# A graph network with a routed FFN: the bias of one node layer and one edge pass is written into the accumulation bank by ScalarE

## The chip, the cores and the metric

One core of a Trainium2 chip. The time is the device time of one execution in microseconds, the median over runs; lower is better.

## The reference

50,000 nodes with 256 features (fp32), 25,000 edges sorted by destination. Three graph convolutions run on the layer-normalised nodes, with a residual, then a routed FFN works on the node rows with the largest routing weights:

```python
# gnn: src, dst with one self loop per node; norm = deg^-1/2[src] * deg^-1/2[dst]
def _gcn_layer(x, src, dst, norm, W, b, n_nodes):
    h = x @ W
    msg = h[src] * norm[:, None]
    out = jax.ops.segment_sum(msg, dst, num_segments=n_nodes)
    return out + b
# x1 = gelu(layer(ln(x), W1, b1)); x2 = gelu(layer(x1, W2, b2)); x = x + layer(x2, W3, b3)
# ffn on ln(x): weights = ln(x) @ wr + br; the best N/2-1 rows:
#   y = (gelu(row @ w1 + fb1) @ w2 + fb2) * weight; the rest stays
# x = x + ffn
```

The biases b1, b2, b3 have 256 values each, one per output feature.

## The kernel before

It works in stages, each a block in which all engines run their own instruction lists and meet only by semaphores:

1. **Set-up** (to about 50 us): edges are loaded and checked for order, weights are split into a high and a low part (`w_hi`, `w_lo`, float32r), and the biases go into `bias_mix` (row 0 the high part, row 1 the low part, all other rows zero). A product of `two_ones` (two rows of ones) with `bias_mix` therefore puts the bias on all 128 partitions.
2. **Node pass** (about 50 to 1355 us): 196 groups of 256 nodes. For each group the three layers run as if a node had no incoming edge: normalise, transpose, split into high and low (`high` L637 on ScalarE, `low` L746 on VectorE), multiply (`multiply(l)`, L597 and `three_passes` L394 to L396), gelu. The layers are staggered: each engine's list holds for iteration i the stages with a lag, so that `multiply(0)`, `multiply(1)`, `multiply(2)` work on groups i-4, i-6 and i-8. Each layer has one bank, `pM[l]`, of 512 columns (two rows of 256 per partition). For layer 3, `residual` (L753, VectorE, lag 9) adds the bank to `xin`; `multiply(2)` of a group waits for the residual of the group before (`x2_done`), which frees the bank. ScalarE's list per iteration is high(0), high(1), high(2), normalise, gelu(0), finish, gelu(1). GpSimd takes a power for the layer norm (`L537`, 1.0 us) in each iteration and issues gathers and scatters of single columns in between (L513, L522, L530), four in most iterations; VectorE's `scales` (L788) waits for that power. The lists are partly written out and partly hardware loops over 28 groups; after group 56 the node degrees are worked out.
3. **Edge passes** (about 1361 to 2430 us): three passes, one a layer, over 196 tiles of 128 edges. GpSimd gathers the source rows (`fetch`, L1016). For tile t: `carry` (L1186, VectorE) adds the previous tile's open segment, the sum product (L1074, TensorE) sums by destination, `add_own` (L1201) adds the node's own row, `turn_tile` (L1084) transposes, `high_tile` (L1116, ScalarE) and `low_tile` (L1209, VectorE) split, `multiply_tile` (L1098 and `three_passes`) multiplies into `pZ[t%2]`, and `gelu_tile` (L1124) writes the tile. TensorE's order in step t is sum(t), turn(t-1), multiply(t-2). VectorE's is carry(t), add_own(t-1), low(t-2). ScalarE's is high(t), gelu(t-1). A multiply waits for its low part (`el_done`) and for the gelu of the tile two before, which frees the bank (`eo_done`). The third pass has a residual in place of the gelu.
4. **Choice and FFN** (2430 us to the end): the best rows are found by counting, then gathered, sent through the FFN and scattered.

The order of work is the order of these lists. A value in a wait that holds the loop's counter costs the engine a register instruction.

Of the kernel before, what the change touches and what calls it, by code (L numbers as in the profile page):

```python
# [12 lines left out]
P = 128  # L13
# [55 lines left out]
def gnn_ffn(nc, x, src, dst, W1, b1, W2, b2, W3, b3, wr, br, w1, fb1, w2, fb2, out):  # L69
# [21 lines left out]
    with ExitStack() as ctx:  # L91
# [212 lines left out]
        def ring(name, shape, dt=F32):  # L304
# [25 lines left out]
        xt_lo = ring("xt_lo", [P, 3, 2, 4, P], F32R)  # L330
        xd = ring("xd", [P, 7, 2, D])
        raw_dst = ring("raw_dst", [P, 2 * U, 6])
        apart, square, spreads = (ring(k, [P, 2 * U]) for k in ("apart", "square", "spreads"))
# [29 lines left out]
            "n_ld", "n_step", "n_turned", "n_root", "n_ready", "n_st"))  # L363

        n_line, xs_done, xc_done = (sem(k) for k in ("n_line", "xs_done", "xc_done"))
        rs_flat, shift_flat, dot_flat = (a[:, :, :].rearrange("p n k -> p (n k)") for a in (rs_all, shift_all, dot_all))
# [32 lines left out]
        with phase() as block:  # L399
# [163 lines left out]
            def _(pe):  # L563
# [15 lines left out]
                last.then_inc(s_flipped, 1)  # L579
                pe.wait_ge(s_bias, 2)  # L580

                sources = (n0, hid1, hid2)
# [10 lines left out]
                def multiply(l):  # L593
                    def stage(v):
                        pe.wait_ge(xl_done[l], v.n + 1)
                        at_least(pe, h_done[l] if l < 2 else x2_done, v.n)
                        t_.matmul(pM[l][:, :], two_ones[:, :], bias_mix[:, l, :], start=True, stop=False, skip_group_check=True)  # L597
                        for s in range(2):
                            last = three_passes(pM[l][:, s * D:(s + 1) * D],
                                                lambda k: xt_hi[:, l, v.at(2), s * 2 + k, :],  # L600
                                                lambda k: xt_lo[:, l, v.at(2), s * 2 + k, :],
                                                lambda k: w_hi[:, l, k, :], lambda k: w_lo[:, l, k, :])
                        last.then_inc(o_done[l], 1)
                    return stage
# [25 lines left out]
            def _(act):  # L630
                nc.scalar.preload_act_table(ACT.Gelu_apprx_tanh)

                def high(l):
# [18 lines left out]
                def normalise(v):  # L652
# [7 lines left out]
                    last.then_inc(n0_done, 1)  # L660

                def finish(v):

                    act.wait_ge(dot_done, v.n + 1)
                    alone(act, sc_done, v.n + LN2 + 1)
                    for s in range(2):
                        pair = xin[:, v.at(U), s * D:(s + 1) * D]
                        last = nc.scalar.activation(pair, pair, ACT.Identity,
                                                    bias=shift_flat[:, bass.ds((v.n + LN2) * 4 + 2 + s, 1)],
                                                    scale=one_rs[:, bass.ds((v.n + LN2) * 2 + s, 1)])  # L670
                    last.then_inc(fin_done, 1)

                stages = [(high(0), 3), (high(1), 5), (high(2), 7), (normalise, 2), (gelu(0), 4), (finish, 12), (gelu(1), 6)]
                plain(0, WARM, NP, stages, U)
# [219 lines left out]
        with phase() as block:  # L894
# [17 lines left out]
        msg = ring("msg", [P, 7, D])  # L912
        own = ring("own", [P, 7, D])
        tot = ring("tot", [P, 2, D])
        et_hi = ring("et_hi", [P, 2, KC, P], F32R)
# [16 lines left out]
            "pz_done", "eo_done", "x2e_done", "mean3_done", "sq3_done", "eps3_done", "pow3_done", "sc3_done", "dot3_done",  # L932
            "fin3_done"))
        e_var, powd_done, scd_done, on_done = (sem(k) for k in ("e_var", "powd_done", "scd_done", "on_done"))
        XE_LD, E_ST, OUT_ST = (sems(k) for k in ("xe_ld", "e_st", "oute_st"))
# [30 lines left out]
        with phase() as block:  # L966
            @block.sync
            def _(sp):
# [21 lines left out]
                def store_edge(v):  # L990
                    if v.at(RING) != RING - 1:
                        sp.wait_ge(fin3_done, v.n + 1)
                        sp.dma_start(edge_out3[v.n], x2[:, v.at(U), :]).then_inc(OUT_ST[v.at(RING)], 16)

                for layer in range(2):
                    for s in range(RING):
# [69 lines left out]
            def _(pe):  # L1066
# [21 lines left out]
                def multiply_tile(layer):  # L1088
                    def stage(v):
                        n = total(layer, v)  # L1090
                        pe.wait_ge(el_done, n + 1)
                        if layer < 2:
                            at_least(pe, eo_done, n - 1)
                        else:
                            if isinstance(v.n, int) and v.n < 2:
                                pe.wait_ge(eo_done, 2 * ET)
                            at_least(pe, x2e_done, v.n - 1)
                        t_.matmul(pZ[v.at(2)][:, 0:D], two_ones[:, :], bias_mix[:, layer, 0:D], start=True, stop=False,  # L1098
                                  skip_group_check=True)
                        three_passes(pZ[v.at(2)][:, 0:D], lambda k: et_hi[:, v.at(2), k, :], lambda k: et_lo[:, v.at(2), k, :],  # L1100
# [7 lines left out]
            def _(act):  # L1108
# [11 lines left out]
                def gelu_tile(layer):  # L1120
# [4 lines left out]
                    return stage  # L1125

                def spread_tile(v):

# [19 lines left out]

                visits(act, lambda layer: [*([] if layer else [(normalise_own, 0)]), (high_tile(layer), 1), (gelu_tile(layer), 2)], 2)
                last_visit(act, [(high_tile(2), 1), (spread_tile, 8), (finish_tile, 19)], 19)  # L1150
# [710 lines left out]
```

## Time and profile before

| | us |
|---|---|
| median of 3 runs (3921.62 to 3925.28) | 3923.98 |
| the profiled execution | 3923.05 |
| its span | 3921.2 |
| TensorE busy (matmuls) | 3465.0, 88% |
| VectorE busy | 2802.2, 71% |
| ScalarE busy | 2251.3, 57% |
| GpSimd busy | 2572.5, 66% |

The span runs from the first to the last instruction of the profiled execution. PE is TensorE (PEld its weight loads), DVE VectorE, ACT ScalarE, POOL GpSimd. A busy share is an average over stages of different kinds; a row of the profile names engine, line, operation, output, inputs, and in brackets how long the engine had been idle before it and what ended that.

### The profile page before, as it was taken

How to read it: one execution, taken by the hardware profiler on the slowest of the kernel's cores; microseconds unless marked ns; L12 is line 12 of the kernel's file. 1: busy time of each engine (PE TensorE's matmuls, PEld its weight loads, DVE VectorE, ACT ScalarE, POOL GpSimd, SP SyncE). 2: the span in 40 equal slices, each digit the busy share in tenths (PEclk: the TensorE clock that was granted, in tenths of full speed). 3: DMA queues.
4: the chain of work that ended last, by engine and by line, in shares of the span. 5: the costliest groups of instructions: out<-in, count | busy, mean ns of one | idle time of the engine just before them, and what ended most of it. 6: DMA issues, size and time to landing. Idle time of an engine off the chain costs nothing. (4 is left out here: it accounts for less than half of the span.)

```text
span 3921.2 us, 89642 instructions
## 1 busy us (share of the span) xinstructions
PE 3465.0 (88%) x24452; PEld 3189.9 (81%) x24452; DVE 2802.2 (71%) x8607; ACT 2251.3 (57%) x4527; POOL 2572.5 (66%) x2713
## 2 busy tenths in 40 slices
PE   4999999999999699989989886106999999999998
PEld 3999899999999687879977665005999999999997
DVE  3888999999988688878879897663444444444454
ACT  2777677677777566755547666003555555555554
POOL 4887577777878787756657666775555555555555
PEclk7999999999999899999999999557999999999999
DMA  5988788888656488978878787561111111111110
GB/s 97 210 210 237 260 284 297 272 292 279 229 203 216 135 266 259 267 236 267 267 217 259 234 241 216 159 183 57 49 47 45 43 43 46 47 47 43 39 33 19
DMA packets 511161, 671.24 MB, mean 171 GB/s; under 512 B 99135, under 2 KB 341686, under 8 KB 510654
## 3 DMA queue, kind: packets, MB, share of 16 engines
q1 hardware_dynamic: 412946, 493.39, 39.9%
q0 software_dynamic: 93456, 173.60, 15.8%
q8 instruction: 154, 2.52, 0.3%
q14 instruction: 205, 1.68, 0.1%
q10 hardware_dynamic: 4400, 0.05, 0.1%
HBM read 322.17 MB, written 356.87 MB: 173 GB/s over the span
## 5 line engine op out<-in xcount | busy, mean ns | idle before, releaser
L1802 DVE TENSOR_TENSOR hid_lo<-hid,hid_hi 128x512 fp32r<-128x512 f32 x416 | 287.7, 692 | 585.8 <-ACT hid_hi L1763 585.8
L396 PE MATMUL bank<-w_hi,xt_lo 128*128 128x256 f32 x2352 | 664.1, 282 | 0.0
L395 PE MATMUL bank<-w_lo,xt_hi 128*128 128x256 f32 x2352 | 662.8, 282 | 0.0
L394 PE MATMUL bank<-w_hi,xt_hi 128*128 128x256 f32 x2352 | 662.4, 282 | 0.0
L1759 ACT ACTIVATE hid<-bank,fb_col 128x512 f32<-128x512 f32 x416 | 287.0, 690 | 553.1 <-PE bank L1699 553.0
L1016 POOL DMA_INDIRECT msg<-rows,got_src x392 | 376.7, 961 | 192.1 <-PE bank L1074 118.7
L637 ACT ACTIVATE xt_hi<-bank 128x512 fp32r<-128x512 f32 x588 | 310.4, 599 | 290.3 <-PE bank L589 288.1
L1713 PE MATMUL bank<-f_hi,hid_hi 128*128 128x256 f32 x1664 | 473.2, 284 | 0.0
L1716 PE MATMUL bank<-f_lo,hid_hi 128*128 128x256 f32 x1664 | 470.9, 283 | 0.0
L1715 PE MATMUL bank<-f_hi,hid_lo 128*128 128x256 f32 x1664 | 470.6, 283 | 0.0
L395 PEld LDWEIGHTS bank<-w_lo,xt_hi 128*128 128x128 f32 x2352 | 446.4, 190 | 26.4
L1655 POOL DMA_INDIRECT out_dram<-y,put_i x208 | 206.9, 995 | 385.5 <-DVE y L1814 339.6
L1074 PE MATMUL bank<-msg,same 128*128 128x256 f32 x1176 | 375.9, 402 | 90.9 <-DVE msg L1186 52.3
L394 PEld LDWEIGHTS bank<-w_hi,xt_hi 128*128 128x128 f32 x2352 | 447.7, 190 | 0.0
L396 PEld LDWEIGHTS bank<-w_hi,xt_lo 128*128 128x128 f32 x2352 | 446.7, 190 | 0.0
L746 DVE TENSOR_TENSOR xt_lo<-bank,xt_hi 128x512 fp32r<-128x512 f32 x588 | 369.2, 683 | 38.1 <-ACT xt_hi L637 38.0
L1186 DVE SCALAR_TENSOR_TENSOR msg<-bank,carry_by,msg 128x256 f32<-128x256 f32 x585 | 281.3, 481 | 114.4 <-PE bank L1074 63.8
L1116 ACT ACTIVATE et_hi<-bank 128x256 fp32r<-128x256 f32 x588 | 223.3, 380 | 214.7 <-PE bank L1084 213.1
L1697 PE MATMUL bank<-fx_hi,f_hi 128*128 128x512 f32 x832 | 330.2, 397 | 2.6 <-DVE wq L1797 2.6
L394 PE MATMUL bank<-w_hi,et_hi 128*128 128x256 f32 x1176 | 331.9, 282 | 0.0
L396 PE MATMUL bank<-w_hi,et_lo 128*128 128x256 f32 x1176 | 331.8, 282 | 0.0
L395 PE MATMUL bank<-w_lo,et_hi 128*128 128x256 f32 x1176 | 331.6, 282 | 0.0
(312 smaller groups left out, 10587.3 us busy)
## 6 DMA issues: line engine op xcount, KB each, us to landing
rows<-hid SPq DMA_DIRECT2D x392, 256.0 KB
rows<-n SPq DMA_DIRECT2D x196, 256.0 KB
rows<-eo SPq DMA_DIRECT2D x392, 128.0 KB
own<-rows SPq DMA_DIRECT2D x392, 128.0 KB
xin<-in_x_dram SPq DMA_DIRECT2D x195, 256.0 KB, 3.3
out_dram<-xin SPq DMA_DIRECT2D x195, 256.0 KB, 4.0
x_dst<-xd SPq DMA_DIRECT2D x98, 256.0 KB
own<-x_dst SPq DMA_DIRECT2D x196, 128.0 KB
```

The lines of the kernel that those rows point to most:

```text
L394: nc.tensor.matmul(out_ps, hi(k), whi(k), start=False, stop=False, skip_group_check=True)
L395: nc.tensor.matmul(out_ps, hi(k), wlo(k), start=False, stop=False, skip_group_check=True)
L396: last = nc.tensor.matmul(out_ps, lo(k), whi(k), start=False, stop=(k == KC - 1), skip_group_check=True)
L637: nc.scalar.activation(xt_hi[:, l, v.at(2), :, :].rearrange("p k c -> p (k c)"), pT[l][:, :], ACT.Copy).then_inc(xh_done[l], 1)
L746: v_.tensor_tensor(xt_lo[:, l, v.at(2), :, :].rearrange("p k c -> p (k c)"), pT[l][:, :], xt_hi[:, l, v.at(2), :, :].rearrange("p k c -> p ...
L1016: g.indirect_dma_start(out=msg[:, t % 7, :], out_offset=None, in_=rows[layer], in_offset=bass.IndirectOffsetOnAxis(ap=ids, axis=0)).then_i ...
L1074: t_.matmul(pS[v.at(2)][:, 0:D], same[:, v.n, :], msg[:, v.at(7), :], start=True, stop=True).then_inc(sum_done, 1)
L1697: t_.matmul(pA[f % 2][:, :], f1_hi[:, i, u], fx_hi[:, k, i, :], start=(i == 0), stop=False)
L1713: t_.matmul(y_ps, hid_hi[:, s, rr], f2_hi[:, f, :], start=(f == 0 and r % 2 == 0), stop=False, skip_group_check=True)
L1715: t_.matmul(y_ps, hid_lo[:, s, rr], f2_hi[:, f, :], start=False, stop=False, skip_group_check=True)
L1716: last = t_.matmul(y_ps, hid_hi[:, s, rr], f2_lo[:, f, :], start=False, stop=last_f, skip_group_check=True)
L1802: v_.tensor_tensor(hid_lo[:, f % 4, :], hid[:, f % 2, :], hid_hi[:, f % 4, :].bitcast(F32), ALU.subtract).then_inc(hl_done, 1)
```

## The change

In the third layer of the node pass and in the second edge pass the bias product of TensorE is left out. In its place ScalarE copies a row tile that holds the bias on all partitions into the bank, and the three passes of products, none of which starts an accumulation afresh, add to it.

- Node pass: `bias_row` is the memory of `w_in` (free once the weights are split); two loads on ScalarE's own DMA queue fill it. `lay_bias` (lag 8) stands in ScalarE's list between `normalise` and `gelu(0)` and waits for `x2_done` of the group before. `multiply(2)` waits for `laid_done` in place of `x2_done`. One product with start=True goes to the bank ahead of the pass (`opened`).
- Second edge pass: `bias2_row` is a new tile, loaded by SP ahead of its other loads. `lay_bias` (lag 0) stands behind `gelu_tile` (lag 2) in ScalarE's list and waits for the gelu of the tile two before. `multiply_tile` of that pass waits for `laid2_done` in place of `eo_done`.

```diff
+        bias_row = w_in[:, :, :].rearrange("p k n -> p (k n)")
...
                 pe.wait_ge(s_bias, 2)
+                t_.matmul(pM[2][:, :], two_ones[:, :], bias_mix[:, 2, :], start=True, stop=True).then_inc(opened, 1)
...
                         pe.wait_ge(xl_done[l], v.n + 1)
-                        at_least(pe, h_done[l] if l < 2 else x2_done, v.n)
-                        t_.matmul(pM[l][:, :], two_ones[:, :], bias_mix[:, l, :], start=True, stop=False, skip_group_check=True)
+                        if l < 2:
+                            at_least(pe, h_done[l], v.n)
+                            t_.matmul(pM[l][:, :], two_ones[:, :], bias_mix[:, l, :], start=True, stop=False,
+                                      skip_group_check=True)
+                        else:
+                            pe.wait_ge(laid_done, v.n + 1)
...
+                act.wait_ge(w_split, 6)
+                for s in range(2):
+                    nc.scalar.dma_start(bias_row[:, s * D:(s + 1) * D],
+                                        b3.rearrange("(o n) -> o n", o=1).to_broadcast([P, D])).then_inc(row_got, 16)
...
+                def lay_bias(v):
+
+                    if isinstance(v.n, int) and v.n == 0:
+                        act.wait_ge(row_got, 32)
+                        act.wait_ge(opened, 1)
+                    at_least(act, x2_done, v.n)
+                    nc.scalar.activation(pM[2][:, :], bias_row[:, :], ACT.Copy).then_inc(laid_done, 1)
...
-                stages = [(high(0), 3), (high(1), 5), (high(2), 7), (normalise, 2), (gelu(0), 4), (finish, 12), (gelu(1), 6)]
+                stages = [(high(0), 3), (high(1), 5), (high(2), 7), (normalise, 2), (lay_bias, 8), (gelu(0), 4), (finish, 12), (gelu(1), 6)]
...
+                sp.dma_start(bias2_row[:, :], b2.rearrange("(o n) -> o n", o=1).to_broadcast([P, D])).then_inc(row2_got, 16)
...
-                        if layer < 2:
+                        if layer == 0:
                             at_least(pe, eo_done, n - 1)
+                        elif layer == 1:
+                            pass
                         else:
...
-                        t_.matmul(pZ[v.at(2)][:, 0:D], two_ones[:, :], bias_mix[:, layer, 0:D], start=True, stop=False,
-                                  skip_group_check=True)
+                        if layer == 1:
+                            pe.wait_ge(laid2_done, v.n + 1)
+                        else:
+                            t_.matmul(pZ[v.at(2)][:, 0:D], two_ones[:, :], bias_mix[:, layer, 0:D], start=True, stop=False,
+                                      skip_group_check=True)
...
+                def lay_bias(v):
+
+                    if isinstance(v.n, int) and v.n == 0:
+                        act.wait_ge(row2_got, 16)
+                    act.wait_ge(eo_done, total(1, v) - 1)
+                    nc.scalar.activation(pZ[v.at(2)][:, 0:D], bias2_row[:, :], ACT.Copy).then_inc(laid2_done, 1)
...
-                visits(act, lambda layer: [*([] if layer else [(normalise_own, 0)]), (high_tile(layer), 1), (gelu_tile(layer), 2)], 2)
+                visits(act, lambda layer: [*([] if layer else [(normalise_own, 0)]), (high_tile(layer), 1), (gelu_tile(layer), 2),
+                                           *([(lay_bias, 0)] if layer == 1 else [])], 2)
```

## Rows read from the trace of the kernel before

**Rows 1.** Busy us and (instructions) by stretch; clock, DMA share and GB/s last.

```profile
core 0 of [0], span 3921.2 us
core 0: us, PE busy (x) PEld busy (x) DVE busy (x) ACT busy (x) POOL busy (x), PEclk, DMA share, GB/s
438.00:575.00 137.00, 137.00 (x1118) 134.09 (x1117) 130.44 (x460) 103.69 (x198) 102.87 (x104) 1.00 0.87 296
...
955.00:1120.00 165.00, 165.00 (x1346) 161.52 (x1344) 150.05 (x537) 125.01 (x238) 135.22 (x133) 1.00 0.70 238
1143.00:1305.00 162.00, 162.00 (x1321) 158.56 (x1320) 139.12 (x491) 122.39 (x234) 131.18 (x130) 1.00 0.59 203
1722.00:2014.00 292.00, 290.89 (x2149) 270.22 (x2147) 234.52 (x582) 150.34 (x391) 178.69 (x189) 0.99 0.86 259
```

**Rows 2.** Waits of 100 to 280 us (total, times, longest); GpSimd's powers in order of time.

```profile
DVE shift_all L788 <- POOL rs_all L537: 21.5, 29, 1.5
...
202.17 1.05 POOL L537 TENSOR_TENSOR rs_all<-veps,minus_half 128x4 f32<-128x4 f32 x1
...
208.31 1.05 POOL L537 TENSOR_TENSOR rs_all<-veps,minus_half 128x4 f32<-128x4 f32 x1
```

**Rows 3.** Instructions in order of time near 1005 us (start, duration, ..., idle before).

```profile
1002.13 0.67 DVE L753 TENSOR_TENSOR xin<-bank,xin 128x512 f32<-128x512 f32 x1
...
1003.06 1.89 DVE L746 TENSOR_TENSOR xt_lo<-bank,xt_hi 128x512 fp32r<-128x512 f32 x3 [0.25 <-ACT xt_hi L637]
...
1006.41 0.39 PE L597 MATMUL bank<-bias_mix,two_ones 128*128 128x512 f32 x1
...
1006.64 0.28 PE L394 MATMUL bank<-w_hi,xt_hi 128*128 128x256 f32 x1
...
1006.76 0.28 PE L395 MATMUL bank<-w_lo,xt_hi 128*128 128x256 f32 x1
...
1008.40 0.67 DVE L753 TENSOR_TENSOR xin<-bank,xin 128x512 f32<-128x512 f32 x1
...
1008.69 1.58 ACT L637 ACTIVATE xt_hi<-bank 128x512 fp32r<-128x512 f32 x3 [1.38 <-PE bank L589]
```

**Rows 4.** Two residual adds in the stretch of 600 to 925 us.

```profile
861.92 0.68 DVE L753 TENSOR_TENSOR xin<-bank,xin 128x512 f32<-128x512 f32 x1
...
868.30 0.67 DVE L753 TENSOR_TENSOR xin<-bank,xin 128x512 f32<-128x512 f32 x1
```

**Rows 5.** GpSimd's gathers near 1025 us, and VectorE's scales in the tail.

```profile
1024.58 0.95 POOL L530 DMA_INDIRECT got_src<-node_tab,src_i  x1 [0.30 <-issue]
1025.84 1.18 POOL L530 DMA_INDIRECT got_dst<-node_tab,dst_safe  x1 [0.31 <-issue]
...
1343.39 0.16 DVE L788 SCALAR_TENSOR_TENSOR shift_all<-mv,rs_all 128x4 f32<-128x4 f32 x1 [3.27 <-POOL rs_all L537]
...
1349.39 0.16 DVE L788 SCALAR_TENSOR_TENSOR shift_all<-mv,rs_all 128x4 f32<-128x4 f32 x1 [3.21 <-POOL rs_all L537]
```

**Rows 6.** First edge pass: a low part and the product that waits for it.

```profile
1543.96 0.42 DVE L1209 TENSOR_TENSOR et_lo<-bank,et_hi 128x256 fp32r<-128x256 f32 x1
...
1544.43 0.39 PE L1098 MATMUL bank<-bias_mix,two_ones 128*128 128x256 f32 x1
```

**Rows 7.** Second edge pass: one tile's step in order of time.

```profile
1902.41 0.59 PE L1074 MATMUL bank<-msg,same 128*128 128x256 f32 x2
...
1902.67 0.39 ACT L1124 ACTIVATE eo<-bank 128x256 f32<-128x256 f32 x1 [0.51 <-PE bank L396]
...
1902.98 0.36 PE L1098 MATMUL bank<-bias_mix,two_ones 128*128 128x256 f32 x1
...
1903.15 0.48 DVE L1186 SCALAR_TENSOR_TENSOR msg<-bank,carry_by,msg 128x256 f32<-128x256 f32 x1 [0.27 <-PE bank L1074]
...
1903.89 0.59 PE L1074 MATMUL bank<-msg,same 128*128 128x256 f32 x2
...
1903.94 0.42 DVE L1209 TENSOR_TENSOR et_lo<-bank,et_hi 128x256 fp32r<-128x256 f32 x1
```

More of the change, by code:

```diff
@@ L363, in gnn_ffn @@
             "n_ld", "n_step", "n_turned", "n_root", "n_ready", "n_st"))
+        laid_done, opened = sem("laid_done"), sem("opened")
+        row_got = sem("row_got")
         n_line, xs_done, xc_done = (sem(k) for k in ("n_line", "xs_done", "xc_done"))
@@ L913, in gnn_ffn @@
         own = ring("own", [P, 7, D])
+        bias2_row = ring("bias2_row", [P, D])
         tot = ring("tot", [P, 2, D])
@@ L933, in gnn_ffn @@
             "fin3_done"))
+        laid2_done, row2_got = sem("laid2_done"), sem("row2_got")
         e_var, powd_done, scd_done, on_done = (sem(k) for k in ("e_var", "powd_done", "scd_done", "on_done"))
```

## The prediction

> **What bounds the kernel now.** I read the busy time by stretch first, then the waits and the instructions in order of time inside each stretch, because this program has no single bound. TensorE is busy for every microsecond of three node stretches, 438 to 575, 955 to 1120 and 1143 to 1305 us, and for 290.9 of the 292 us of the second edge pass [rows 1]. Elsewhere another engine sets the pace, and the reader should find four regimes.
>
> Node pass, one group of 256 nodes after another:
> - From 58 us to about 330 us GpSimd sets it. VectorE's `scales` waits for GpSimd's power 29 times between 100 and 280 us, and the power returns every 6.14 us (208.31 - 202.17) [rows 2]. TensorE works off a lead here.
> - In the three full stretches VectorE's residual add returns every 6.27 us (1008.40 - 1002.13), VectorE idles 0.25 us for ScalarE's high part, and that part idles 1.38 us for TensorE's transposes [rows 3]. TensorE is the bound.
> - From 600 to 925 us the residual returns every 6.38 us (868.30 - 861.92) with no idle behind it [rows 4]. VectorE is the bound, and TensorE waits for it.
> - The tail after 1305 us is GpSimd's again: 6.00 us from one `scales` to the next (1349.39 - 1343.39), VectorE idle 3.2 us each time [rows 5].
>
> Second edge pass: one tile each 1.48 us, made of 0.57 us from the sum product to the bias product and 0.91 us from there to the next sum (1902.41, 1902.98, 1903.89) [rows 7].
>
> **The change part by part.**
>
> *TensorE, node pass.* One 512-column product goes per group. It starts at 1006.41 and its follower at 1006.64, so it takes 0.23 us; a 256-column product takes 0.12 (1006.64 to 1006.76) [rows 3]. TensorE's floor falls from 6.27 to 6.04 us. Over 196 groups that would be 45 us, but only where TensorE is the bound.
> - 58 to 330 us: nothing, since GpSimd's 6.14 stands [rows 2]. From there to 384 us TensorE's 6.27 is replaced by 6.14 for six groups or so, then by 6.04 for six: about 2 us.
> - 438 to 575: 137/6.27 = 22 groups [rows 1]. VectorE's own floor is 6.27 - 0.25 = 6.02 [rows 3], which meets TensorE's 6.04. 22 x 0.22 = 4.8 us.
> - 600 to 925: nothing, VectorE's 6.38 stands [rows 4].
> - 955 to 1120: 26 groups; 26 x 0.23 = 6.0 at most. I take 5, because GpSimd is near its limit: the last gather's issue takes 1.18 us here, and the power starts right behind it [rows 5].
> - 1143 to 1305: 26 groups. Here TensorE would run at 6.04, but the tail hands the end of the pass to GpSimd, which carries its own backlog there. Its period without waiting is between 6.00 (tail) and 6.14 (first stretch) [rows 2, 5]; at 6.07 the gain is 26 x 0.19 = 4.9 us.
>
> Sum for the node pass: 2 + 4.8 + 5 + 4.9 = 16.7 us. Bounds: 8 and 21.
>
> *ScalarE, node pass.* One copy of 128x512 into the bank is added per group, queued behind `normalise` and ahead of the first gelu. No row shows a copy into a bank. A 512-wide copy out of one takes 0.60 us [rows 3], a 256-wide activation in the edge pass 0.39 [rows 7]; I take 0.6 and 0.4, with 0.3 and 0.75 as ends. ScalarE idles 1.38 us per group in front of the high part [rows 3], so in the full stretches 0.6 fits. The copy waits for the previous residual, which starts at 1002.13 and takes 0.67 us, while ScalarE has three high parts of 0.6 us and `normalise` to do first; the product that needs it comes at 1006.41. In the stretch where VectorE bounds, the copy holds both gelus and the next three high parts back until the residual is done. They are needed by VectorE only after the next residual, a full period later, and about 5.6 us of ScalarE work (at most 4.9, the period less its 1.38 of idle, plus 0.6 and some for register work) fits in 6.38. Zero; without that cover the price would be the overrun, times 51 groups (325/6.38).
>
> *TensorE, second edge pass.* One 256-column product per tile goes, 0.12 us [rows 3], 196 x 0.12 = 22.5 us if TensorE stays the bound. It doesn't quite. What is late next is a ring through VectorE: sum product 1902.41, carry 1903.15 (+0.74), low part 1903.94 (+0.79) for 0.42, end 1904.36, then the products of that tile [rows 7]. How soon TensorE follows a low part is seen in the first edge pass: end 1543.96 + 0.42 = 1544.38, product at 1544.43, 0.05 us [rows 6]. So from a sum to the products of the next step it takes at least 0.74 + 0.79 + 0.42 + 0.05 = 2.00 us, and from there to the sum after, now 0.91, is 0.80 without the bias. That ring spans two tiles: (2.00 + 0.80)/2 = 1.40 us per tile. TensorE alone would give 1.36. Gain 0.08 x about 190 steady tiles = 15 us; ends 22.5 (the ring is looser than I read it) and 0 (see ScalarE).
>
> *ScalarE, second edge pass.* The new order is high part, gelu, copy. The next high part cannot start before the copy gives way, and the copy waits for its own engine's gelu. The ring: products, gelu 1.17 later (1902.67 against 1901.50, that is 1902.98 less a period) or 1.05 without the bias, 0.39 of gelu, copy 0.4, high part 0.39, low part 0.42, and about 0.1 of hand-overs: 2.75 us for two tiles, 1.38 per tile [rows 7]. It lies just under VectorE's 1.40, so it decides only if the copy takes over 0.45.
>
> *Waits and queues.* The multiply of that pass exchanges its wait for the gelu of two tiles before for one on the copy, which follows the same gelu by 0.4 us and is over a step early. SP issues one more row load ahead of the first edge loads, half a microsecond, while the messages are later still; ScalarE issues two row loads behind the weight split, before its first normalise, while VectorE prepares the biases. One opening product runs while TensorE has no work. All zero; 1 us at most if uncovered.
>
> Total: 16.7 + 15 = 31.7, less nothing: 3923.0 for the profiled execution itself (its span of 3921.2 and 1.8 around it), so 3891.3; on the median of 3924.0, 0.9 above it, 3892. The FFN stage, the first and the third edge pass keep their work and their time.
>
> **A rule weighed.** The 1.18 us issue at 1025.84 lies beside VectorE's route products, whose two inputs are both in SBUF; the one before it takes 0.95 [rows 5]. The Trainium skill, "SBUF — State Buffer", section "Who interferes with whom", says that a VectorE instruction with two SBUF inputs contends with a GpSimd instruction that reads SBUF. By that rule the extra 0.23 us stays however fast TensorE is, GpSimd keeps 6.27 us, and the 5 us of the stretch at 955 and the 4.9 of the next are lost: the first rival. The trace agrees that such a lengthening exists; against it as a bound speaks that no VectorE wait for the power is listed in these two stretches, though all of GpSimd's work there runs at the same 6.27 us.
>
> **The rivals.**
> - *GpSimd holds the node pass.* Its power becomes the late one in both later stretches. For it: the issue of 1.18 and the two stretches that it already bounds. Time: 3892 + 9.9 = 3902.
> - *TensorE's full gain in the edge pass.* The rings are looser and node stretches give all: 21 + 22.5 = 43.5 us, 3880. Against it: a 0.10 us margin between low part and product is all there is today [rows 7].
> - *ScalarE eats the edge pass.* If the copy takes 0.6 us, its ring gives (2.75 + 0.2)/2 = 1.48, no gain there: 3892 + 15 = 3907.
> - *Slower.* The same ring with a copy of 0.75 us: (2.75 + 0.35)/2 = 1.55 per tile, 0.07 x 196 = +14 us, while the node copy of twice that width, 1.5 us, overruns the 1.38 us of idle and takes the node gain too. 3924 + 14 = 3938. It decides from a copy of 0.6 us on. Against it: no plain ScalarE copy of this width is seen over 0.39.
> - *It does nothing,* because the three passes wait elsewhere: 3924. Against it: TensorE's 100% in four stretches.
>
> **How the numbers follow.** Forecast 0.50; GpSimd 0.14; full gain 0.12; ScalarE eats 0.12; nothing 0.07; slower 0.05. The range 3878 to 3912 holds the first four, with the ends of the unknown copy. A difference under 0.2% (7.8 us) can't be told from no change. Faster 0.86, same 0.09, slower 0.05.
>
> **What would show it.** In the changed profile: in the stretches near 500, 1000 and 1200 us the residual every 6.03 to 6.08 us; near 700 us still 6.38; in the second edge pass 1.40 us per tile, with the products 0.05 us behind the low part; the copy 0.6 us in the node and 0.4 us in the edge pass; the second edge pass shorter by 15 us. I am wrong if the copy is much longer, if the residual adds stay 6.27 apart, or if the tiles stay at 1.48.

## The result, and the profile after

The changed kernel takes 3890.98 us (median of 4 runs, 3886.36 to 3893.04) against 3922.80 for the kernel before on the same chip. The ratio is 0.9918, 95% interval 0.9901 to 0.9935. A second set on another chip gave 3893.09, ratio 0.9926 [0.9913, 0.9940]. The time is 1 us from the forecast of 3892, and that is partly luck: two terms of the sum were off, in opposite directions, and they cancelled.

The two profiled executions differ by 36.6 us of span (3921.2 and 3884.6): 23.1 in the node pass (first to last residual, 1251.4 to 1228.3), 6.7 in the second edge pass (its low parts, 302.8 to 296.1), 4.7 in the first and 1.7 in the third edge pass, 0.9 behind them, less some 0.4 lost ahead of the node pass and between the stages. The second profile of the same program has 20.6, 7.5, 2.9 and 1.4 for the first four, so single stages repeat within some 2 us.

Busy time by stretch, in the columns of [rows 1]:

```profile
438.00:575.00 137.00, 133.37 (x1090) 131.08 (x1089) 131.74 (x467) 109.65 (x220) 105.66 (x106) 0.99 0.89 304
600.00:925.00 325.00, 314.29 (x2511) 301.36 (x2510) 305.48 (x1057) 262.08 (x502) 246.53 (x251) 1.00 0.86 286
955.00:1120.00 165.00, 162.31 (x1329) 159.66 (x1328) 150.93 (x539) 133.90 (x267) 133.94 (x136) 0.99 0.70 234
1143.00:1305.00 162.00, 162.00 (x1342) 159.61 (x1341) 140.77 (x498) 132.40 (x263) 131.92 (x135) 1.00 0.60 202
...
1700.00:1976.00 276.00, 276.00 (x1911) 252.11 (x1910) 230.47 (x573) 205.67 (x573) 174.70 (x185) 1.00 0.89 269
...
1720.00:2012.00 292.00, 282.02 (x1915) 254.52 (x1914) 234.50 (x600) 199.64 (x559) 178.98 (x189) 0.98 0.86 259
```

TensorE is still full, or nearly so, in the node stretches that it bounds. In the second edge pass (low parts to 1977 us) it is listed as busy throughout, 276.0 of 276 us; the 10 us missing from 1720 to 2012 us are the passage to the third pass, which [rows 1] stops short of. TensorE's wait in this pass is under 0.1 us a tile, too short for a busy share to show; it is read from the distances between starts.

Instructions of the changed kernel near 1005, 865 and 1205 us (start, duration; L773 is the residual add, L680 the copy), answering [rows 3, 4]:

```profile
865.15 0.67 DVE L773 TENSOR_TENSOR xin<-bank,xin 128x512 f32<-128x512 f32 x1
...
871.52 0.68 DVE L773 TENSOR_TENSOR xin<-bank,xin 128x512 f32<-128x512 f32 x1
...
1001.42 1.58 ACT L649 ACTIVATE xt_hi<-bank 128x512 fp32r<-128x512 f32 x3 [1.03 <-PE bank L593]
...
1002.17 0.67 DVE L773 TENSOR_TENSOR xin<-bank,xin 128x512 f32<-128x512 f32 x1
...
1002.76 1.87 DVE L766 TENSOR_TENSOR xt_lo<-bank,xt_hi 128x512 fp32r<-128x512 f32 x3
...
1008.09 0.67 DVE L773 TENSOR_TENSOR xin<-bank,xin 128x512 f32<-128x512 f32 x1
...
1204.99 0.69 DVE L773 TENSOR_TENSOR xin<-bank,xin 128x512 f32<-128x512 f32 x1 [0.22 <-PE bank L399]
...
1211.04 0.69 DVE L773 TENSOR_TENSOR xin<-bank,xin 128x512 f32<-128x512 f32 x1 [0.21 <-PE bank L399]
```

The residual returns every 6.37 us near 865 (6.38 before), 5.92 near 1005 (6.27 before), and 6.05 near 1205. The 5.92 is a stretch of some ten groups in this execution; the median from 955 to 1120 us is 6.05, and in the second profile the same groups run at 6.05.

All copies of the changed kernel, both widths (duration in ns: least, median, most), and what they waited for:

```profile
L680 ACT ACTIVATE bank<-w_in x196: 577/603/624, 88.2 to 1316.2; 128x512 f32<-128x512 f32 x196
its engine sat idle before it (us, times) until:
  DVE xin L773: 63.5, 88
who waited for it (us, times):
  PE bank L397: 20.3, 10
...
L1160 ACT ACTIVATE bank<-bias_row x196: 382/388/391, 1683.2 to 1976.6; 128x256 f32<-128x256 f32 x196
```

0.60 and 0.39 us, as forecast. TensorE waited for the node copy in 10 of 196 groups, and 10.1 of those 20.3 us are one wait behind group 47, where the degrees are worked out.

One tile of the second edge pass in the changed kernel, in order of time, answering [rows 7]:

```profile
1871.57 0.30 PEld L1097 LDWEIGHTS bank<-msg,same 128*128 128x128 f32 x2
1871.60 0.67 PE L1097 MATMUL bank<-msg,same 128*128 128x256 f32 x2
1871.76 0.42 DVE L1245 TENSOR_TENSOR et_lo<-bank,et_hi 128x256 fp32r<-128x256 f32 x1
1871.85 0.38 ACT L1152 ACTIVATE eo<-bank 128x256 f32<-128x256 f32 x1 [0.36 <-PE bank L399]
...
1872.10 0.38 PE L1107 MATMUL bank<-ident,tot 128*128 128x128 f32 x2
...
1872.24 0.37 PE L397 MATMUL bank<-w_hi,et_hi 128*128 128x256 f32 x1
...
1872.27 0.39 ACT L1160 ACTIVATE bank<-bias_row 128x256 f32<-128x256 f32 x1
...
1872.41 0.48 DVE L1222 SCALAR_TENSOR_TENSOR msg<-bank,carry_by,msg 128x256 f32<-128x256 f32 x1 [0.24 <-PE bank L1097]
...
1873.02 0.30 PEld L1097 LDWEIGHTS bank<-msg,same 128*128 128x128 f32 x2
```

The sum product (L1097) returns after 1.45 us (1870.15, 1871.60), not 1.40. It starts at 1871.60, the carry (L1222) that reads it starts 0.81 later, lasts 0.48, and the next sum, which reads what the carry wrote, starts 0.15 behind its end: 1.45, the whole period. Medians over the loop's tiles: 0.818 + 0.484 + 0.147 = 1.449. This ring spans one tile; the one that I had taken for the bound spans two. That such a sum closes proves nothing by itself, since every ring closes in a steady state; which ring is tight is settled below.

### The profile page after: what moved, and what is told of

It reads as the page before. It is cut to its first block and busy times, and to the rows that moved or that the text cites. A ratio compares the mean times of both kernels' runs of the same rounds, so it can differ in the third digit from the quotient of the medians.

```text
span 3884.6 us, 89257 instructions
## 1 busy us (share of the span) xinstructions
PE 3420.8 (88%) x24061; PEld 3142.1 (81%) x24061; DVE 2801.5 (72%) x8607; ACT 2395.1 (62%) x4919; POOL 2559.9 (66%) x2713
## 5 line engine op out<-in xcount | busy, mean ns | idle before, releaser
L397 PE MATMUL bank<-w_hi,xt_hi 128*128 128x256 f32 x2352 | 669.8, 285 | 26.1 <-ACT bank L680 20.3
L397 PEld LDWEIGHTS bank<-w_hi,xt_hi 128*128 128x128 f32 x2352 | 448.2, 191 | 36.4 <-issue 31.5
L1097 PE MATMUL bank<-msg,same 128*128 128x256 f32 x1176 | 387.9, 412 | 86.4 <-DVE msg L1222 46.7
L766 DVE TENSOR_TENSOR xt_lo<-bank,xt_hi 128x512 fp32r<-128x512 f32 x588 | 369.0, 682 | 24.1 <-ACT xt_hi L649 23.2
L1222 DVE SCALAR_TENSOR_TENSOR msg<-bank,carry_by,msg 128x256 f32<-128x256 f32 x585 | 281.1, 480 | 105.5 <-PE bank L1097 56.9
L397 PE MATMUL bank<-w_hi,et_hi 128*128 128x256 f32 x1176 | 349.6, 297 | 0.5 <-DVE et_lo L1245 0.5
L1749 PEld LDWEIGHTS bank<-f_hi,hid_hi 128*128 128x128 f32 x1664 | 317.8, 191 | 15.8
```

The lines of the kernel that those rows point to most:

```text
L397: nc.tensor.matmul(out_ps, hi(k), whi(k), start=False, stop=False, skip_group_check=True)
L766: v_.tensor_tensor(xt_lo[:, l, v.at(2), :, :].rearrange("p k c -> p (k c)"), pT[l][:, :], xt_hi[:, l, v.at(2), :, :].rearrange("p k c -> p ...
L1097: t_.matmul(pS[v.at(2)][:, 0:D], same[:, v.n, :], msg[:, v.at(7), :], start=True, stop=True).then_inc(sum_done, 1)
L1749: t_.matmul(y_ps, hid_hi[:, s, rr], f2_hi[:, f, :], start=(f == 0 and r % 2 == 0), stop=False, skip_group_check=True)
```

## The experiments

The periods below are medians of the distance from one residual add (node pass) or one low part (second edge pass) to the next. Lengths run from the first residual add or low part to the last; those of passes 2 and 3 run from the last low part of the pass ahead, so they hold the passage between the passes. All are worked out from the starts in each trace, in us. "Late" is groups 161 to 187, "loop" groups 80 to 130, "41 to 47" the time from residual 41 to residual 47.

| kernel | span | 41 to 47 | groups 55-73 | loop | late | node pass | edge pass 1 | tile in pass 2 | pass 2 | pass 3 |
|---|---|---|---|---|---|---|---|---|---|---|
| before | 3921.2 | 55.9 | 6.27 | 6.37 | 6.27 | 1251.4 | 336.7 | 1.480 | 302.8 | 418.2 |
| after | 3884.6 | 52.0 | 6.05 | 6.37 | 6.05 | 1228.3 | 332.0 | 1.450 | 296.1 | 416.5 |
| after, again | 3889.8 | 52.0 | 6.05 | 6.37 | 6.05 | 1230.8 | 333.8 | 1.450 | 295.3 | 416.8 |
| node pass alone | 3902.9 | 52.0 | 6.05 | 6.37 | 6.05 | 1232.8 | 337.6 | 1.480 | 301.9 | 416.7 |
| edge pass alone | 3913.9 | 55.9 | 6.28 | 6.37 | 6.27 | 1253.4 | 333.6 | 1.449 | 295.8 | 417.5 |
| written out | 3870.1 | 52.0 | 6.03 | 6.04 | 6.05 | 1211.7 | 352.5 | 1.409 | 289.3 | 403.0 |
| carry alone | 3863.9 | 52.0 | 6.03 | 6.37 | 6.03 | 1232.5 | 336.0 | 1.360 | 280.4 | 402.4 |
| no edge bias | 3892.1 | 52.0 | 6.05 | 6.37 | 6.05 | 1229.9 | 333.1 | 1.449 | 295.0 | 420.2 |
| copy of 512 | 3899.3 | 54.6 | 6.05 | 6.37 | 6.03 | 1235.2 | 334.5 | 1.449 | 297.2 | 417.7 |
| no node copy | 3881.9 | 51.4 | 6.03 | 6.37 | 6.03 | 1226.0 | 331.6 | 1.449 | 296.2 | 416.9 |
| all written out | 3851.2 | 52.0 | 6.03 | 6.04 | 6.05 | 1215.1 | 331.6 | 1.409 | 290.6 | 400.7 |
| node written out | 3873.6 | 52.0 | 6.03 | 6.03 | 6.03 | 1209.3 | 351.9 | 1.450 | 295.1 | 405.0 |
| no node products | 3882.3 | 51.3 | 5.93 | 6.36 | 6.03 | 1220.4 | 334.2 | 1.449 | 296.1 | 418.0 |

**The change in halves.** First the changed kernel again, unedited.

> The changed kernel once more, as the yardstick of this set. Both theories: 0.992 of the kernel before, some 32 us less.

Then the node part alone (in the second edge pass the bias product and the wait for the gelu are back, and its copy and row load are gone) and the edge part alone (the reverse).

```diff
-                        if layer == 0:
+                        if layer < 2:
...
-                                           *([(lay_bias, 0)] if layer == 1 else [])], 2)
+                                           ], 2)
```

> The node pass as changed, the second edge pass as before. If the node pass gave most of the gain, because TensorE's lead is no longer used up: 20 to 25 us under the kernel before, and the second edge pass at 1.48 us per tile. If the parts came as the prediction had them: 17 us.

```diff
-                        if l < 2:
...
-                            pe.wait_ge(laid_done, v.n + 1)
+                        at_least(pe, h_done[l] if l < 2 else x2_done, v.n)
+                        t_.matmul(pM[l][:, :], two_ones[:, :], bias_mix[:, l, :], start=True, stop=False, skip_group_check=True)
...
-                stages = [(high(0), 3), (high(1), 5), (high(2), 7), (normalise, 2), (lay_bias, 8), (gelu(0), 4), (finish, 12), (gelu(1), 6)]
+                stages = [(high(0), 3), (high(1), 5), (high(2), 7), (normalise, 2), (gelu(0), 4), (finish, 12), (gelu(1), 6)]
```

> The second edge pass as changed, the node pass as before. By the ring of sum product and carry: 1.45 us per tile, 6 to 9 us under the kernel before, and the residual adds of the node pass 6.27 us apart again. By the prediction's ring through the low part: 1.40 us per tile and 15 us.

Measured: node part 3898.34, ratio 0.9940 [0.9926, 0.9953]; edge part 3915.96, ratio 0.9984 [0.9975, 0.9993], against 3922.43. That is -24.1 and -6.5 us; the sum, 30.6, is what both together give (29.3 in this set, 31.8 in the first), so the halves don't touch each other. The edge part is worth under half of the 15 us forecast, and the node part more than its 16.7.

**VectorE's loops written out.**

```diff
-                turning(dve, HOOK + U, HOOK + 3 * U, more, U)
+                plain(HOOK + U, HOOK + 3 * U, NP, more, U)
...
-                visits(dve, lambda layer: [*([] if layer else [(make_same, 0)]), (carry(layer), 1), (add_own(layer), 2),
-                                           (low_tile(layer), 3)], 3)
...
+                    if layer == 0:
+                        plain(0, U, ET, stages, U)
+                        turning(dve, U, ET, stages, U)
+                        plain(ET, ET + 3, ET, stages, U)
+                    else:
+                        plain(0, ET + 3, ET, stages, U)
```

> The changed kernel with VectorE's list written out in place of its loops, for groups 84 to 139 of the node pass and for the whole second edge pass. If VectorE's 6.38 us per group and the 0.82 us from sum product to carry hold register work of the loops: 6.05 us per group in 55 groups, some 18 us, and 1.42 us per tile, some 5 us, so 0.994 of the changed kernel. If they don't, or if fetching the longer program costs as much: no change or slower.

Measured: 3875.57, ratio 0.9882 [0.9867, 0.9897]. Groups 80 to 130 run at 6.04 in place of 6.37, and tiles at 1.41 in place of 1.45. The kernel is 17.5 us under the changed one of its set, where 23 had been expected: the first edge pass became 18 us longer and the third 13 us shorter, both with the same instructions as before, which no theory of mine said; two later runs go after that.

**The carry cut out of the ring.** In the second edge pass the carry reads `msg` instead of the sum's bank and doesn't wait for it. This kernel, the next three and the one without bias products were run once each, so they are read by their profiles, not by their times.

```diff
-                        dve.wait_ge(sum_done, n)
+                        if layer != 1:
+                            dve.wait_ge(sum_done, n)
...
+                                                 in0=msg[:, v.at(7), :] if layer == 1 else pS[(v.off - 1) % 2][:, 0:D],
```

> In the second edge pass the carry takes the message twice and does not read or wait for the sum of the tile before; nothing else differs. Ring of sum product and carry: it is cut, so the tile falls from 1.45 to TensorE's own 1.36 to 1.38 us. ScalarE's order, or a ring through gelu, copy, high part and low part: 1.45 stays.

Instructions of this kernel in order of time:

```profile
1869.83 0.59 PE L1097 MATMUL bank<-msg,same 128*128 128x256 f32 x2
...
1870.39 0.36 PE L397 MATMUL bank<-w_hi,et_hi 128*128 128x256 f32 x1
...
1871.19 0.59 PE L1097 MATMUL bank<-msg,same 128*128 128x256 f32 x2
...
1871.22 0.42 DVE L1247 TENSOR_TENSOR et_lo<-bank,et_hi 128x256 fp32r<-128x256 f32 x1
...
1871.76 0.36 PE L397 MATMUL bank<-w_hi,et_hi 128*128 128x256 f32 x1
```

A tile takes 1.36 us, TensorE's floor as the prediction had it. So a ring through the carry was the bound, and not ScalarE's order. By itself the run doesn't say which ring: the one through the low part, as I had drawn it, begins with the same wait of the carry for the sum, and is cut too (what is left of it leads over `add_own`). Two things in the traces decide. The first product of a tile (L397) follows TensorE's own transposes (L1107) by 0.138 us in every kernel, as a median: in the kernel before, where the low part had ended 0.100 us ahead of it, as well as in the changed one, where it had ended 0.068 ahead. So TensorE doesn't wait for the low part. And the kernel with VectorE's list written out is 0.041 us shorter from the second sum product to the carry (0.527 and 0.486), and its tile 0.041 us (1.450 and 1.409): all of it comes through, where a ring over two tiles would pass on half. Of my two rings the one named wasn't the bound.

The pair of sum products lasts 0.59 us here and 0.67 above. From the first to the second it is 0.216 us as a median in the kernel before and 0.291 in the changed one, but from the start of their weight load (PEld L1097) to the second it is 0.332 and 0.322. The work didn't get longer: behind the carry the weight load starts late, and the product is listed 0.03 us after it and not 0.12.

This kernel's span of 3863.9 says nothing of the carry: its third edge pass is 14 us shorter than the changed kernel's with the same instructions, as in the written-out kernel.

**No bias in the second edge pass at all** (no copy, no product, first product of the bank with start=True), and **the copy of 512 columns** in place of 256.

```diff
-                                           *([(lay_bias, 0)] if layer == 1 else [])], 2)
+                                           ], 2)
```

> In the second edge pass neither the bias product nor the copy: no bias at all there, the first product starts the sum. Ring of sum product and carry: 1.45 us per tile as with the copy, so the copy costs nothing. ScalarE's order: below 1.45, down to 1.37.

```diff
-                    nc.scalar.activation(pZ[v.at(2)][:, 0:D], bias2_row[:, :], ACT.Copy).then_inc(laid2_done, 1)
+                    nc.scalar.activation(pZ[v.at(2)][:, :], bias2_row[:, :], ACT.Copy).then_inc(laid2_done, 1)
```

> In the second edge pass the copy is 512 columns wide in place of 256 (the second half of the bank is not used): 0.60 us in place of 0.39. By the prediction's sum for ScalarE's ring: (2.75 + 0.2)/2 = 1.48 us per tile. By the ring of sum product and carry alone, with 0.26 us between the end of the high part and the low part: no or hardly any change, 1.45 to 1.46.

Without a copy the tile takes 1.449 us, with 0.39 us of it 1.450, with 0.60 us of it 1.449, and the pass 1 us more at most (297.2 against 296.1). ScalarE with the wide copy, in order of time:

```profile
1871.25 0.38 ACT L1154 ACTIVATE eo<-bank 128x256 f32<-128x256 f32 x1
...
1871.66 0.60 ACT L1162 ACTIVATE bank<-bias_row 128x512 f32<-128x512 f32 x1
...
1872.20 0.37 ACT L1146 ACTIVATE et_hi<-bank 128x256 fp32r<-128x256 f32 x1
...
1872.62 0.42 DVE L1247 TENSOR_TENSOR et_lo<-bank,et_hi 128x256 fp32r<-128x256 f32 x1
1872.70 0.38 ACT L1154 ACTIVATE eo<-bank 128x256 f32<-128x256 f32 x1
```

ScalarE is busy for 195 of the 220 us from 1740 to 1960 us here (163.5 with the narrow copy), and the high part ends (1872.57) 0.05 us ahead of the low part that reads it: with 0.6 us the copy is close to deciding, but it gives 1.45 and not the 1.48 of the prediction's ring. That ring took the copy at its full 0.6; from its start to that of the high part it is 0.54, so successive instructions of ScalarE overlap a little.

**No copy in the node pass** (the first product of layer 3's bank starts it; no bias there).

> In the node pass's third layer neither the bias product nor the copy: no bias there. If ScalarE's copy is hidden everywhere: the residual adds come as in the changed kernel, 6.05 us apart near 500, 1000 and 1200 us, 6.38 near 700. If the copy costs: closer together.

Periods stay within 0.02 us of those with the copy, and the node pass is 2 to 5 us shorter (1226.0 against 1228.3 and 1230.8), the size by which two profiles of one kernel differ. The copy is hidden but for a few groups where the bound changes (51.4 for 52.0 from residual 41 to 47).

**The two openings for more.** One kernel leaves the bias products of layers 1 and 2 out too; two write VectorE's list out, once everywhere and once in the node pass alone.

```diff
-                            t_.matmul(pM[l][:, :], two_ones[:, :], bias_mix[:, l, :], start=True, stop=False,
-                                      skip_group_check=True)
...
-                                                lambda k: w_hi[:, l, k, :], lambda k: w_lo[:, l, k, :])
+                                                lambda k: w_hi[:, l, k, :], lambda k: w_lo[:, l, k, :], first=(l < 2 and s == 0))
```

> The changed kernel with the bias products of layers 1 and 2 of the node pass left out as well (nothing takes their place; the first product of each bank starts the accumulation). TensorE's floor falls from 6.04 to about 5.58 us per group, so what comes next shows itself. If GpSimd is next (the first rival of the prediction): late stretches (groups 134 to 187) at 6.00 to 6.07, waits of VectorE for the power listed there. If VectorE is next: 6.02 near 500 us, where it adds up degrees, and 5.3 to 5.9 in the late stretches. In both cases the groups 15 to 41 stay at 6.13 and those in the loop at 6.37.

VectorE's waits from 1143 to 1305 us in that kernel (total, times, longest):

```profile
DVE shift_all L806 <- POOL rs_all L540: 24.9, 27, 2.7
```

In every group VectorE waits for GpSimd's power, as the first rival said, at 6.03 us; in the changed kernel that row is absent in this stretch. So GpSimd is the next bound in the late stretches, 0.02 us below TensorE's 6.05: the rival had the right engine and a wrong price. A further bias product less is worth next to nothing there. Elsewhere it isn't: groups 55 to 73 run at 5.93, where the prediction had put VectorE's own floor at 6.02, and the whole pass is 8 us shorter (1220.4).

```diff
-                turning(dve, HOOK + U, HOOK + 3 * U, more, U)
+                plain(HOOK + U, HOOK + 3 * U, NP, more, U)
```

> The changed kernel with VectorE's list written out for node groups 84 to 139 alone; the edge passes keep their loops. Theory: node pass 17 to 18 us shorter, groups 84 to 139 at 6.04 us, and nothing else by itself, 3873. Rival: the gaps at the loop wraps of the edge passes depend on where the code lies in the program, and move: the first edge pass up to 18 us longer or the third up to 14 us shorter, so 3859 to 3890 with the node pass the same.

> The changed kernel with VectorE's list written out for node groups 84 to 139 and for all three edge passes (no loop on VectorE there, the same instructions). Theory (loops cost VectorE register work at each wait, and a stall at each wrap): node pass 17 to 18 us shorter (groups 84 to 139 at 6.04 us in place of 6.37), second edge pass 1.41 us per tile (289 us in place of 296), and the gaps of several us that VectorE shows at the wraps of the first and third pass go: these passes 10 us shorter each. Sum about 3847. Rival (a written-out list has to be fetched too, and pays the same gaps wherever it runs): the node pass and the second pass as said, the others unchanged: about 3865.

Node pass alone written out: 3875.05, ratio 0.9882 [0.9867, 0.9897]. Everything written out: 3848.26 (5 runs, 3844.23 to 3853.02), ratio 0.9808 [0.9795, 0.9822], the fastest of all, 42.7 us below the changed kernel. VectorE's waits put down to "issue" (nothing that the profile shows), in us, times and longest. In the first edge pass (1352 to 1675 us), of the kernel with the node pass written out:

```profile
DVE same L1210 <- issue: 23.2, 11, 5.1
```

of the changed kernel:

```profile
DVE same L1210 <- issue: 1.8, 3, 1.5
```

and of the kernel with all written out:

```profile
DVE same L1210 <- issue: 0.4, 1, 0.4
```

In the third pass (1990 to 2370 us) of the same three, in the same order:

```profile
DVE msg L1222 <- issue: 11.9, 4, 3.4
```

```profile
DVE msg L1222 <- issue: 21.9, 4, 5.9
```

```profile
DVE et_lo L1245 <- ACT et_hi L1144: 9.2, 4, 2.8
DVE shift_e L1277 <- POOL rs_e L1084: 2.1, 1, 2.1
DVE msg L1222 <- PE bank L1097: 0.9, 2, 0.5
```

The three kernels have the same instructions of the first edge pass on every engine but VectorE's form of them (loop or list). The stalls come every 28 tiles, which is where the loop turns (low parts 52, 80, 108, 136 and 164 in the first pass, 473, 501, 529 and 557 in the third), and how long they are depends on what stands ahead of the loop in the program: 20 us in a pass where there were 2. The node-only kernel's time, 3875, is near the 3873 of its first theory by chance: its first pass is 20 us longer and its third 11 shorter, as the rival had it. With no loop on VectorE the stalls are gone from it in both passes, and in the third pass a smaller wait for ScalarE is left at the same four places, where ScalarE's own loop still turns. The rival (a written-out list pays the same gaps) falls. The theory's sum, 3847, came true with its parts off: between the two profiled executions the node pass gave 13 us, the second pass 5 and the third 16 where 10 had been expected, the first none, for the changed kernel had no such gaps there to lose. Why a loop's turn costs more in one program than in another stays open.

## Why the prediction came out right, step by step

- **Node pass, 58 to 330 us: nothing.** Right to 290 us: 6.13 us before and after, GpSimd's. From there on the kernel before already runs at TensorE's 6.26.
- **330 to 384 us: 2 us. Mis-sized: 5.4.** From residual 28 to 41 (266 to 347 us) it is 81.2 us before and 79.7 after, and from 41 to 47 it is 55.9 and 52.0. The term took GpSimd's 6.14 for six groups and then TensorE's 6.04. Residual adds of the changed kernel there, in order of time:

```profile
345.45 0.69 DVE L773 TENSOR_TENSOR xin<-bank,xin 128x512 f32<-128x512 f32 x1
351.59 0.69 DVE L773 TENSOR_TENSOR xin<-bank,xin 128x512 f32<-128x512 f32 x1
356.87 0.69 DVE L773 TENSOR_TENSOR xin<-bank,xin 128x512 f32<-128x512 f32 x1
362.14 0.68 DVE L773 TENSOR_TENSOR xin<-bank,xin 128x512 f32<-128x512 f32 x1
367.41 0.69 DVE L773 TENSOR_TENSOR xin<-bank,xin 128x512 f32<-128x512 f32 x1
```

  Behind 351.59 the period falls to 5.27 for three groups and 5.48 for one, under TensorE's floor; before, all are 6.27. A floor bounds an engine's average, and not each group: while GpSimd held the pass at 6.13, TensorE (6.04 now) could work ahead, and when GpSimd's load falls the others live on that lead. Before, TensorE at 6.27 had used its lead up by 290 us. I had written of that lead, and left it out of the sum. That the lead is the cause is read from the rows (each kernel without the node part has 55.9 us from residual 41 to 47, each with it 52.0 or less but one: the kernel with the wide edge copy has 54.6, and it had run at 6.07 and not 6.13 over the eleven groups ahead, so with less lead to gain), not tested by itself.
- **438 to 575 us: 4.8 us.** Right: 22 x (6.27 - 6.05) = 4.8; from residual 54 to 74 it is 125.3 before and 120.9 after.
- **600 to 925 us: nothing.** Right, 6.37. The reason is narrower than "VectorE is the bound": it is VectorE's loop. Written out, the same work runs at TensorE's 6.04, and 13 to 19 us come off the node pass.
- **955 to 1120 and 1143 to 1305 us: 5 and 4.9 us.** Low: 7.3 from residual 133 to 160, and 6.1 from 160 to 188 (7.6 and 6.1 in the second profile). I had held both down for GpSimd, which doesn't bind until 6.03. At 0.22 us a group the first would be 6; the rest stands in a few groups that run under TensorE's 6.05 and in one long one, and which they are differs between the two profiles.
- **The rule weighed.** It cost nothing. The gathers of `got_dst` from 955 to 1120 us take 1079 ns in the mean before and 964 after, and the long issue beside VectorE's route products [rows 5] is gone from the place (below). What decides is the moment, not that the two lie side by side: before, 26 of the 47 gathers of `got_dst` begin 0.10 to 0.15 us after a route product (L797) has begun, and take 1.15 to 1.20 us. After, four of the 98 gathers of both kinds begin 0.07 to 0.12 us behind one, and still take 1.17 to 1.23; those that begin 0.3 us or more behind one, or ahead of one, take 0.94 to 1.02. The change of period moved the two against each other, so a contention seen in one phase of a schedule isn't a floor. The Trainium skill, "SBUF — State Buffer", section "Who interferes with whom", names the pair of instructions that contend; the trace before agreed with it (1.18 against 0.95 us).

```profile
1024.18 0.96 POOL L533 DMA_INDIRECT got_dst<-node_tab,dst_safe  x1 [0.30 <-issue]
1025.44 0.95 POOL L533 DMA_INDIRECT got_src<-node_tab,src_i  x1 [0.30 <-issue]
1026.69 0.95 POOL L533 DMA_INDIRECT got_dst<-node_tab,dst_safe  x1 [0.30 <-issue]
```

- **Second edge pass, 15 us. This is the step that failed:** "What is late next is a ring through VectorE: sum product, carry, low part, then the products of that tile", 1.40 us per tile. What is late next is the shorter ring, from the sum to the carry and back to the next sum, one tile long. I never wrote this ring down. Counted from the sum product, as I counted the other, it would have looked harmless: 0.74 [rows 7], 0.48 for the carry and the 0.15 seen since give 1.37, under my 1.40. But what waits for the carry is the weight load ahead of the sum product, and the kernel before shows where that stood:

```profile
1902.30 0.31 PEld L1074 LDWEIGHTS bank<-msg,same 128*128 128x128 f32 x2
...
1903.78 0.31 PEld L1074 LDWEIGHTS bank<-msg,same 128*128 128x128 f32 x2
```

  From weight load to carry it is 0.85 us, the carry takes 0.48, and the next weight load comes 0.15 behind its end (1903.63): 1.48. In the changed kernel the three are 0.84, 0.48 and 0.13, which is 1.45 (medians 0.859, 0.484, 0.137 before and 0.849, 0.484, 0.116 after). So the ring was within 0.03 us of binding before the change, and a tile could gain that and no more. The gain is 6.5 to 7.5 us.
- **ScalarE's copy in the edge pass: no cost.** Right (no copy, the same 1.449), and the rivals that rested on it fall, at 0.39 us and even at 0.60.
- **Waits, queues and the first and third edge pass: zero.** Not quite: the first pass is 3 to 5 us shorter, and the third 1.5. With the node part alone the first isn't (337.6), with the edge part alone it is (333.6), though the pass has the same work in each, and the kernel with the carry cut, which holds both parts, has 336.0. Given what moving code did to the same pass, that is a likely cause; it wasn't tested.

The sum: 23.1 for the node pass in place of 16.7 (5.4 + 4.4 + 7.3 + 6.1 = 23.2 by the distances above), 7 in place of 15, and 4 to 6 in the first and third edge pass that no step had. That is the 36.6 us between the profiled executions; the medians differ by 31.8. The second profile has 20.6 for the node pass, with 3.5 us lost between residuals 74 and 133.

## What to carry to other kernels

When an engine is taken off the critical path, list every ring through it, the one-step rings above all, with the hand-overs, and close each at the instruction that really waits (here the weight load, not the product behind it): the period of today less the ring's length is all that can be gained. To tell two rings apart, shorten one leg by a known amount and see whether all of it or half comes through. Where a pass has several bounds one after another, carry the leads along: an engine made faster pays back more at the place where the bound changes than its saving per group. And look at the form of the list before the work in it: loops on VectorE cost more here (42.7 us by the medians, 33.4 between the two profiled executions) than the whole change brought (31.8).

## What had not been expected of the hardware

- A loop costs VectorE at least 0.33 us in a node group (6.37 against 6.04, where TensorE bounds), and 0.04 us per tile in the edge ring, for the same arithmetic. The traces list 326 register instructions of VectorE from 620 to 900 us in the changed kernel and none in the one written out.
- At a loop's turn an engine can stand still for 3 to 6 us with no wait shown, and the amount depends on code elsewhere: 1.8 or 23.2 us over one pass with that pass unchanged. TensorE was then busy for 0.05 us of 2150 to 2154, and its granted clock behind the gap is 0.50 of full speed, 1.2 in place of 2.4 GHz. The stretch of the changed kernel right behind a gap of 5.5 us of VectorE, columns as in [rows 1]:

```profile
2154.00:2156.00 2.00, 2.00 (x7) 1.71 (x8) 2.00 (x9) 0.31 (x1) 0.00 (x0) 0.50 0.00 0
```

- The hand-over from VectorE to TensorE isn't one number: the weight load that waits for the carry starts 0.116 us behind the carry's end, while in [rows 6] the product of the next stage starts 0.05 us behind the low part's end.
